# Gates of two expert tiles spread side by side on the row halves of the array

**Trace summary.** One profiled execution on the slowest core, in us unless ns is written; L12 is line 12 of the kernel. 1 busy time (PEld: TensorE's weight loads), 2 busy tenths in 40 slices (PEclk: granted clock), 3 DMA queues, 4 the chain that ended last, 5 costly groups with the idle time before them and its releaser, 6 DMA issues. The chain is left out here.

```text
span 3021.8 us, 37301 instructions
## 1 busy us (share of the span) xinstructions
PE 2519.3 (83%) x13462; PEld 960.6 (32%) x13462; DVE 2203.2 (73%) x3293; ACT 1349.7 (45%) x2203; POOL 654.0 (22%) x726
## 2 busy tenths in 40 slices
PE   3233999999999999999999659499289996499997
PEld 3221333333333333333333423132133332422222
DVE  7587899999999999999765344665776663266675
ACT  3211565555555555555555334454244444233332
POOL 1176433333333343330000200000222221100000
PEclk9755999999999999999999679699599997599998
DMA  3132111111111111110000000000000000000001
GB/s 112 29 103 87 57 45 55 46 53 45 54 44 53 46 54 46 50 50 1 1 1 1 1 5 1 1 1 1 4 1 2 1 2 1 16 1 1 1 1 29
DMA packets 50450, 83.30 MB, mean 28 GB/s; under 512 B 23216, under 2 KB 33456, under 8 KB 50272
## 3 DMA queue, kind: packets, MB, share of 16 engines
q0 software_dynamic: 24576, 67.14, 7.5%
q1 hardware_dynamic: 25696, 13.83, 1.7%
HBM read 78.11 MB, written 2.10 MB: 27 GB/s over the span
## 5 line engine op out<-in xcount | busy, mean ns | idle before, releaser
L1658 ACT ACTIVATE l0a_ex<-l0a_p_s 128x512 f32<-128x512 f32 x1024 | 555.9, 595 | 594.6 <-PE l0a_p_s L1522 591.5
L1819 DVE TENSOR_REDUCE l0a_down<-l0a_p_m 128x1 f32<-128x1024 f32 x512 | 624.9, 1221 | 137.6 <-PE l0a_p_m L1505 136.9
L1445 POOL DMA_INDIRECT tkd_patch<-pixels,tk_I_all x512 | 507.1, 990 | 714.0 <-DVE tkd_half L1729 572.3
L1534 PE MATMUL l0a_p_z<-l0a_ex,l0a_V_two 128*64 128x512 f32 x2048 | 552.7, 618 | 0.2 <-ACT l0a_ex L1658 0.2
L1522 PE MATMUL l0a_p_s<-l0a_q_full,l0a_K_two 64*128 64x512 f32 x2048 | 527.4, 593 | 10.1 <-ACT l0a_ex L1658 10.1
L994 DVE TENSOR_REDUCE q1a_part<-q1a_p_r 128x4 f32<-128x512 f32 x288 | 180.6, 685 | 90.8 <-PE q1a_p_r L826 72.1
L1505 PE MATMUL l0a_p_m<-l0a_K_bf,l0a_q_bf 64*128 64x512 bf16 x1024 | 202.8, 393 | 25.9 <-DVE l0a_down L1819 25.9
L2183 PE MATMUL m1e_p_a<-m_X_all,m1e_w_in 64*128 64x512 f32 x352 | 199.4, 646 | 16.5 <-DVE m1e_spread L2266 16.0
L2256 ACT ACTIVATE m1e_act_h<-m1e_p_a 128x512 f32<-128x512 f32 x176 | 105.1, 597 | 238.0 <-PE m1e_p_b L2183 238.0
L1522 PEld LDWEIGHTS l0a_p_s<-l0a_q_full,l0a_K_two 64*128 64x128 f32 x2048 | 198.3, 191 | 35.9 <-ACT l0a_ex L1658 20.8
L934 ACT ACTIVATE q1a_ex<-q1a_p_s 128x1024 f32<-128x1024 f32 (+1 forms) x192 | 145.5, 808 | 138.9 <-PE q1a_p_s L873 138.1
(11 more groups left out here) (415 smaller groups left out, 3460.9 us busy)
## 6 DMA issues: line engine op xcount, KB each, us to landing
tks_patch<-patches SPq DMA_DIRECT2D x8, 1024.0 KB, 5.5
tkd_patch<-pixels,tk_I_all POOLq DMA_INDIRECT x512
l0a_q_full<-l0a_shift SPq DMA_DIRECT2D x128, 4.0 KB
out_tokens<-g_hid SPq DMA_DIRECT2D x1, 2048.0 KB, 11.1
m1e_w_in<-w SPq DMA_DIRECT2D x2, 340.0 KB
q1a_Q_all<-q1a_shift SPq DMA_DIRECT2D x32, 4.0 KB
m1e_w<-w SPq DMA_DIRECT2D x1, 320.0 KB
l1a_q_full<-l1a_shift SPq DMA_DIRECT2D x16, 4.0 KB
```

The source lines that it names most:

```text
L1445: nc.gpsimd.indirect_dma_start(out=patch[r][:, n, :], out_offset=None, in_=d["pixels"], in_offset=bass.IndirectOffsetOnAxis(ap=I_all[:, ta ...
L1534: nc.tensor.matmul(p_z[e * C:(e + 1) * C, :], V_two[:, b % 2, t, :], ex[:, (2 * u + e) % RE, :], start=(t == 0), stop=(t == T - 1)).then_i ...
L1658: nc.scalar.activation(ex[:, c % RE], p_s[c % 3][:], ACT.Exp).then_inc(exp_done, 1)
L1819: reduce(down[i % 2][:, t:t + 1], p_m[:], AX.X, ALU.max, negate=True).then_inc(m_taken, 1)
```

**Starting point.**

- time, median of 3 runs (lowest to highest): 3016.13 us (3011.26 to 3022.09)
- profiled execution, its own time: 3023.5 us
- its span: 3021.8 us
- TensorE busy over the span: 2519.3 us (83%)
- VectorE busy over the span: 2203.2 us (73%)
- 2700 to 2900 us, in the second expert layer: TensorE busy: 100.00 of each 100 us, granted clock 1.00
- the same stretch: VectorE, ScalarE busy: 69.88 and 69.44, 31.76 and 32.23 of each 100 us

**Task.**

```python
# flat: 8192 tokens x 64; NE = 8 experts, HID = 170, TOPK = 2
probs = jax.nn.softmax(flat @ router_w.T, axis=-1)
tp, ti = jax.lax.top_k(probs, TOPK)
tp = tp / (jnp.sum(tp, axis=-1, keepdims=True) + 1e-09)
weights = jnp.sum(tp[..., None] * jax.nn.one_hot(ti, NE), axis=1)
out = jnp.zeros_like(flat)
for e in range(NE):
    hh = jax.nn.silu(flat @ w1[e].T) * (flat @ w3[e].T)
    out = out + weights[:, e:e + 1] * (hh @ w2[e].T)
return x + out
```

**Change tried.** In the second expert layer the spreading matrix and the three gate parts are laid 16 rows apart, twice: on rows 0 to 39 and again on rows 64 to 103. Spreading happens at odd q alone: after `first(q)` the gates of tiles q-1 and q are spread by two products, one on each row half. For an even q nothing is spread in its own step. The gates' last copy takes 40 columns instead of 8 and waits for the copy's last part, and the layer loads the spreading matrix six times instead of three. The first expert layer keeps its form.

```diff
@@ gates
-            split(nc.vector, step, at["gate"], g_s[:, :, 0:E], g_s[:, :, 32:32 + E],
-                  g_s[:, :, 64:64 + E], gate[:], g_rest[:])
-            nc.vector.tensor_copy(g_s[:, :, 96:96 + E], g_s[:, :, 0:E]).then_inc(step, 1)
+            G = 32 if layer else 16
+            split(nc.vector, step, at["gate"], g_s[:, :, 0:E], g_s[:, :, G:G + E],
+                  g_s[:, :, 2 * G:2 * G + E], gate[:], g_rest[:])
+            if layer:
+                nc.vector.tensor_copy(g_s[:, :, 96:96 + E], g_s[:, :, 0:E]).then_inc(step, 1)
+            else:
+                dve.wait_ge(step, at["g_lo"])
+                nc.vector.tensor_copy(g_s[:, :, C:C + 2 * G + E], g_s[:, :, 0:2 * G + E]).then_inc(step, 1)
@@ experts
-        loads = [(spread_raw[k * 32:k * 32 + E, 0:hidden], w["spread"]) for k in range(3)]
+        at_rows = [32 * k for k in range(3)] if gelu else [C * r + 16 * k for r in range(2) for k in range(3)]
+        loads = [(spread_raw[k:k + E, 0:hidden], w["spread"]) for k in at_rows]
@@ spread_gate
                 q = n * NK + k
-                need(pe, gated_done, q - 1)
-                nc.tensor.matmul(p_g[q % 2][:], spread[:, k * P:(k + 1) * P], G_all[:, n * CH:(n + 1) * CH],
-                                 start=True, stop=True).then_inc(g_made, 1)
+                if gelu:
+                    need(pe, gated_done, q - 1)
+                    nc.tensor.matmul(p_g[q % 2][:], spread[:, k * P:(k + 1) * P], G_all[:, n * CH:(n + 1) * CH],
+                                     start=True, stop=True).then_inc(g_made, 1)
+                elif q % 2 == 1:
+                    need(pe, gated_done, q - 1)
+                    for r in range(2):
+                        n, k = divmod(q - 1 + r, NK)
+                        nc.tensor.matmul(p_g[r][:], spread[half(r), k * P:(k + 1) * P],
+                                         G_all[half(r), n * CH:(n + 1) * CH], start=True, stop=True).then_inc(g_made, 1)
```

**Outcome.** Change in run time: +0.78%.

The changed kernel takes 3045.59 us (median of 10 runs, 3029.47 to 3049.21) against 3020.94 us (10 runs, 3011.26 to 3025.29) of the kernel before: a ratio of 1.0078, 95% interval 1.0059 to 1.0096. It is 24.65 us slower.

What follows compares the result with a forecast made beforehand. TensorE was taken to bound the second expert layer; the loop about 19 us slower, plus 1 to 3 us for the wider copy and some 2 us for loads, together +22 us: 3038 us, range 3022 to 3052 us.

Steps and rivals of the forecast that it cites:

- What bounds: Second expert layer: TensorE bounds it; once running, its first products wait 0.5 us in all for a gated tile.
- The length of the wait: Behind a spread with nothing between: 0.39 us, 0.03 handover, 0.69 gating, about 0.05 more; 1.16 us until TensorE goes on.
- The cost of an exposed pair: Pairs with nothing between spread and next first product: each 1.16 - 0.64 = 0.52 us longer.
- The hidden pairs: Pairs where sums or a turn stand behind the spread: wait mostly hidden, four pairs each 0.11 us shorter.
- The eleventh pair: The one pair of eleven over two chunks that was forecast 0.32 us shorter.
- The count: Of 11 pairs over two chunks, six have nothing between: three in the odd chunk, one in the even, two at borders.
- The sum: Over two chunks net 3.1 - 0.4 - 0.3 = 2.4 us longer, times 8: loop about 19 us slower.
- Ahead of the loop: Before the second expert layer's loop: the wider copy adds 1 to 3 us, three more loads some 2 us.
- The strongest other side: Gating hides behind TensorE's queue everywhere, removed spreads come back whole: about 2992 us; chance of faster by over 0.3%: 0.11.
- the 28 us of removed spreads: Second expert layer: one spread in two removed, 88 x 0.32 = 28 us of TensorE time.
- two halves at once: The paired half-array spreads were assumed to run at once as the first products do; one spread costs 0.32 us.

**Why the prediction was right.**

The main cause of the slowdown: the gates of every second tile came one step later than before, and the next first products, which stand behind the spread in TensorE's program, waited until that tile was gated. With only this wait relaxed, so that the first products ask for the multiplied tile and not for the gated one, the changed kernel fell from 3045.59 to 2995.76 us, below the 3020.94 us of the kernel before; in the kernel before the same edit gave 3020.85 us, no change.

In what follows a pair is the stretch from one spread of two tiles to the next, two steps. It is exposed where the next thing that TensorE does behind the spread needs the tiles just spread, and hidden where sums of older tiles or a turn (which transposes a finished chunk) stand between.

- **What bounds.** The prediction took TensorE as the bound of the second expert layer. It was busy 100.00 of each 100 us before; in the changed kernel 87, at the same granted clock of 1.00, and its idle time for gated tiles was 34.2 us ahead of the first products and 13.5 us ahead of the sums.
- **The length of the wait.** Predicted 1.16 us from the spread to the next first product, measured 1.30 us (spread to gating 0.47, gating 0.69, gating to TensorE 0.14). Both handovers were taken too short: 0.42 us for the first, 0.05 us for the second.
- **The cost of an exposed pair.** Predicted 0.52 us, measured 4.33 us inside an odd chunk against 3.77 us before (2.39 us for a step with sums, 1.38 us for one without): 0.56 us. The wait was 0.14 us longer than thought, but the first products ahead of the spread took 0.96 us (2822.69 to 2823.65) instead of 1.06. These two errors nearly cancel, which is luck.
- **The hidden pairs.** Four were forecast 0.11 us shorter. Two took 3.56 us (spreads at 2849.37 and 2852.93) against 3.77, 0.21 us shorter: the wait behind the spread was as forecast (2.63 us to the second first products, 2.58 forecast), the first products ahead of the next spread were again shorter. One, behind a turn, was 0.06 us shorter. One was 0.12 us longer, because VectorE also adds a finished chunk to the result (0.41 us) between its two gatings. The eleventh pair, forecast 0.32 us shorter, was 0.28 us shorter.
- **The count.** Six exposed pairs in eleven make 48 in 88. The trace counts 40 waits ahead of the first products, of which eight are short (0.50 us at 2844.88, the place with the added chunk); the other 32 and 16 of the 17 waits ahead of the sums make 48.
- **The sum.** From a spread to the one two chunks later it took 46.71 us (2823.65 to 2870.36) against 44.16 us (2801.23 to 2845.39) before, 2.55 us more where 2.4 was forecast. The exposed pairs cost 0.56 us each inside the odd chunk, but 0.76 us in the even chunk and 0.27 and 0.48 us at the borders, so the one price of 0.52 us for all six holds in their sum alone. The loop was forecast 19 us longer and grew by 20.3 us.
- **Ahead of the loop.** Forecast about 3 us. The wider copy added 0.54 us (0.83 us for 2560 bf16 elements a row), below the 1 to 3 us forecast; the three more loads lengthened the wait for them by 1.3 us (0.7 us in two other kernels with the same loads), where 2 us was forecast. The loop's start moved by 1.7 us. Forecast in all +22 us; the profiled spans differ by 22.0 us, the medians by 24.65 us.
- **The strongest other side.** Had the gating hid behind TensorE's other work everywhere, 2992 us was named, by the 28 us of removed spreads. The changed kernel with the shorter wait comes near that state: 2995.76 us, with 15.9 us of waits at the chunk borders left. So the price of the removed work was about right in sum, but its main reason was another: with the half-array spreads left in their own steps, one by one, and nothing made at once, the kernel took 2996.22 us. A gain of that size comes from the form of the array alone. Pairing adds to it inside a chunk (3.18 us for a pair with the shorter wait, 3.35 to 3.60 us with the spreads one by one), and the waits at the borders take it back: over two chunks 40.88 against 40.95 us.

That last point is the one step of the prediction that the runs correct: it priced two halves at once at one full spread and gave the form of the array no price. A first product followed by an instruction of its own form was 0.43 us from it, followed by a full-array spread 0.52 to 0.53 us. The Trainium skill, "TensorEngine Tiling (Array Packing)", section "Tiling Modes", says that a change of the tiling mode drains TensorE. The traces here agree with that in direction, at about 0.10 us per change; that it is a drain, and not a weight load that comes later, they don't show apart.

**What to carry to other kernels.**

Before two small products are put together, ask when the first of them is needed, and what stands behind it in the program of that engine: work saved on the bounding engine is lost if the part that is left comes late and makes that engine wait. Walk the order through one whole period of the program (here two chunks, since 11 is odd), because a wait is hidden wherever other work happens to stand between. And look at each wait for what it really protects: here the first products waited for the gating although only the activation and the multiplication read what they overwrite, which cost nothing until the gates came late.

**What was not expected of the hardware.**

Keeping TensorE in one form of the array is worth about 0.10 us per change saved: 0.43 against 0.53 us from a 64-row f32 product to the next instruction. It shows from the other side too: a full-array product followed a full-array spread after 0.22 us and a half-array spread after 0.31 us.

A spread on one row half lets the product on the other half start 0.11 us after it and the one on its own half 0.21 us after it, against 0.32 us for both behind a full-array spread. The product on the free half can then start ahead of one that stands before it in the program: the w3 product at 2823.84, the w1 product at 2823.94, in the kernel with half-array spreads in their own steps.

Together, with the turns' loss, these gave 23.7 us in 176 steps of that kernel (355.6 to 331.9 us), 0.13 us per step, with no instruction fewer in the loop.
